# Four mixers on one core: the last row statistics in two parts, eigenvector products inside the last slots, and a denser second pass

## What was changed

`PACE` of pass two goes from two halves in five steps to four in nine, which makes 28 of 25. The last row statistics are taken in two parts of 32 matrices; the first part joins the list of halves. The transpose of Z and the two products for `U` and `UT` move into TensorE's slots 30 and 31, into bank 7, and their evictions into parts 5 and 7 of `vectors`. ScalarE normalises the last mixer's groups 0 and 1 in slots 30 and 31, and takes the second root after the first pair's copies. Odd groups of the last mixer use banks 5, 4, 6 and 7 in place of 4, 5, 6 and 7.

```diff
-PACE = ((3, (2,)), (5, (2, 4)))
+PACE = ((3, (2,)), (9, (2, 4, 6, 8)))
...
-    return halves + [("stats_1", 5)]
+        if k == NG + NG // 2 + 2:
+            halves.append(("stats_2", 5))
+        if k == NG + NG // 2:
+            halves.append(("stats_1", 5))
+    return halves + [("stats_1", 6)]
...
-COLUMNS = {1: slice(0, B), 2: slice(0, B), 3: slice(0, B // 2), 4: slice(B // 2, B), 5: slice(0, B)}
+COLUMNS = {1: slice(0, B), 2: slice(0, B), 3: slice(0, B // 2), 4: slice(B // 2, B), 5: slice(0, B // 2), 6: slice(B // 2, B)}
...
+        def last_bank(g, n):
+            return bank[(5, 4, 6, 7)[n] if g % 2 else n]
...
# ScalarE
+                if S == GROUPS - 2:
+                    e.wait_ge(ln_rdy, 5)
+                if GROUPS - 2 <= S < GROUPS:
+                    ln(S + 2 - GROUPS, r_h)
...
-            root(5)
-            e.wait_ge(ln_rdy, 5)
...
+                if 2 * it == NG // 2:
+                    e.wait_ge(ln_rdy, 6)
                 for g in pair:
-                    ln(g, r_h)
+                    if it:
+                        ln(g, r_h)
                 for g in pair:
                     e.wait_ge(r_s0, g + 1)
-                    copy(T[g % 2][1], bank[4 * (g % 2)], r_a)
+                    copy(T[g % 2][1], last_bank(g, 0), r_a)
+                if not it:
+                    root(6)
...
# TensorE
+                if S == GROUPS - 2:
+                    e.wait_ge(z_rdy, 1)
+                    e.transpose(bank[7][:, 0:P], Z[:, :], ident[:, :]).then_inc(z_ps, 1)
+                if S == GROUPS - 1:
+                    e.wait_ge(y_rdy, 1)
+                    mm(bank[7][:, ds(P, P)], QT[:, :], Y[:, :]).then_inc(u_ps, 1)
+                    mm(bank[7][:, ds(2 * P, P)], Y[:, :], QT[:, :]).then_inc(u_ps, 1)
...
-            e.wait_ge(z_rdy, 1)
-            e.transpose(bank[2][:, 0:P], Z[:, :], ident[:, :]).then_inc(z_ps, 1)
-            e.wait_ge(y_rdy, 1)
-            mm(bank[3][:, 0:P], QT[:, :], Y[:, :]).then_inc(u_ps, 1)
-            mm(bank[6][:, 0:P], Y[:, :], QT[:, :]).then_inc(u_ps, 1)
...
+                    if g == 1:
+                        e.wait_ge(q_x, NG)
...
# VectorE
                     TS(Z[:, :], Zn[:, :], c("sign"), None, ALU.mult).then_inc(z_rdy, 1)
+                    e.wait_ge(z_ps, 1)
+                    e.tensor_copy(out=Y[:, :], in_=bank[7][:, 0:P]).then_inc(y_rdy, 1)
+
+                if part == 7:
+                    e.wait_ge(u_ps, 2)
+                    e.tensor_copy(out=U[:, :], in_=bank[7][:, ds(P, P)]).then_inc(u_sb, 1)
+                    e.tensor_copy(out=UT[:, :], in_=bank[7][:, ds(2 * P, P)]).then_inc(u_sb, 1)
...
-            stats_2(5)
-            for part in range(VECTORS, 6):
-                vectors(part)
-            e.wait_ge(z_ps, 1)
-            e.tensor_copy(out=Y[:, :], in_=bank[2][:, 0:P]).then_inc(y_rdy, 1)
-            e.wait_ge(u_ps, 2)
-            e.tensor_copy(out=U[:, :], in_=bank[3][:, 0:P]).then_inc(u_sb, 1)
-            e.tensor_copy(out=UT[:, :], in_=bank[6][:, 0:P]).then_inc(u_sb, 1)
+            stats_2(6)
```

More of the change, by code:

```diff
@@ L201, in needs @@
     return h
-for _n in (3, 4):
+for _n in (3, 4, 5):
     ROOTS_AFTER[max(S for S in SLOTS if needs(S) <= HALF.index(("stats_1", _n)) + 1)] = _n
@@ L609, in _ @@
                     e.activation(sg[n % 2][:, 0:w], prod[:, 0:w], ACT.Sign).then_inc(sgn_ready, 1)
-            root(5)
-            e.wait_ge(ln_rdy, 5)
             for it in range(NG // 2):
                 pair = (2 * it, 2 * it + 1)
+                if 2 * it == NG // 2:
+                    e.wait_ge(ln_rdy, 6)
                 for g in pair:
-                    ln(g, r_h)
+                    if it:
+                        ln(g, r_h)
                 for g in pair:
                     e.wait_ge(r_s0, g + 1)
-                    copy(T[g % 2][1], bank[4 * (g % 2)], r_a)
+                    copy(T[g % 2][1], last_bank(g, 0), r_a)
+                if not it:
+                    root(6)
                 for g in pair:
                     e.wait_ge(r_s1, g + 1)
-                    e.activation(T[g % 2][2][:, :], bank[4 * (g % 2) + 1][:, :], ACT.Relu, bias=l3b1[:, 0:1]).then_inc(r_hid, 1)
+                    e.activation(T[g % 2][2][:, :], last_bank(g, 1)[:, :], ACT.Relu, bias=l3b1[:, 0:1]).then_inc(r_hid, 1)
         @blk.tensor
@@ L851, in _ @@
                     e.wait_ge(r_h, g + 1)
-                    each(bank[4 * (g % 2)], part(T[g % 2][0]), whole(U)).then_inc(r_s0, 1)
+                    each(last_bank(g, 0), part(T[g % 2][0]), whole(U)).then_inc(r_s0, 1)
                 for g in pair:
                     e.wait_ge(r_a, g + 1)
-                    mm(bank[4 * (g % 2) + 1][:, :], l3w1[:, :], T[g % 2][1][:, :]).then_inc(r_s1, 1)
+                    if g == 1:
+                        e.wait_ge(q_x, NG)
+                    mm(last_bank(g, 1)[:, :], l3w1[:, :], T[g % 2][1][:, :]).then_inc(r_s1, 1)
                 for g in pair:
                     e.wait_ge(r_hid, g + 1)
-                    each(bank[4 * (g % 2) + 2], part(T[g % 2][2]), whole(l3w2)).then_inc(r_s2, 1)
+                    each(last_bank(g, 2), part(T[g % 2][2]), whole(l3w2)).then_inc(r_s2, 1)
                 for g in pair:
@@ L862, in _ @@
                         e.wait_ge(r_out, g - 1)
-                    mm(bank[4 * (g % 2) + 3][:, :], UT[:, :], T[g % 2][3][:, :]).then_inc(r_s3, 1)
+                    mm(last_bank(g, 3)[:, :], UT[:, :], T[g % 2][3][:, :]).then_inc(r_s3, 1)
         @blk.vector
@@ L1352, in _ @@
                     e.wait_ge(r_s2, g + 1)
-                    TT(half4(T[g % 2][3]), half4(bank[4 * (g % 2) + 2]), b2rep[:, :].unsqueeze(1).to_broadcast([P, GB, P]), ALU.add).then_inc(r_o2, 1)
+                    TT(half4(T[g % 2][3]), half4(last_bank(g, 2)), b2rep[:, :].unsqueeze(1).to_broadcast([P, GB, P]), ALU.add).then_inc(r_o2, 1)
                 for g in pair:
@@ L1357, in _ @@
                         e.wait_ge(out_done[g % 2], 16 * (g // 2))
-                    TT(half4(T[g % 2][5]), half4(bank[4 * (g % 2) + 3]), X[:, ds(g * GB, GB), :], ALU.add).then_inc(r_out, 1)
+                    TT(half4(T[g % 2][5]), half4(last_bank(g, 3)), X[:, ds(g * GB, GB), :], ALU.add).then_inc(r_out, 1)
 def kernel(x, adj, L0_gnn_Wg0, L0_gnn_bg0, L0_gnn_Wg1, L0_gnn_bg1, L0_gnn_Wih, L0_gnn_Whh, L0_gnn_bih, L0_gnn_bhh,
```

## The computation

```python
h = relu(layernorm(x)); x = x + L0(h)   # two graph products, then four small LSTMs
h = relu(layernorm(x)); x = x + L1(h)   # graph attention
h = relu(layernorm(x)); x = x + L2(h)   # masked attention
h = relu(layernorm(x)); x = x + L3(h)   # spectral mixer

def L3(features, A, W1, b1, W2, b2):
    deg = sum(A, 0) + sum(A, 1) - diagonal(A)
    d = where(deg > 0, rsqrt(deg), 0)
    L_norm = d[:, None] * (diag(deg) - A) * d[None, :]
    _, U = eigh(L_norm)
    agg = einsum('mn,bnd->bmd', U.T, features)
    out = relu(agg @ W1 + b1) @ W2 + b2
    return einsum('nm,bmd->bnd', U, out)
```

## The kernel as it stood

| | before |
|---|---|
| time, median of 3 (lowest to highest) | 985.03 us (984.87 to 987.29) |
| the profiled execution: time, span | 983.8 us, 981.8 us |
| TensorE busy | 843.4 us (86%) |
| VectorE busy | 766.3 us (78%) |
| ScalarE busy | 501.8 us (51%) |
| GpSimd busy | 183.0 us (19%) |
| normalisation `T<-X,nbias,rstd` on ScalarE | 256 instructions, mean 487 ns |
| TensorE busy, granted clock, 888 to 908 us | 19.21 of 20 us, 1.00 |
| TensorE busy, granted clock, 908 to 918 us | 2.02 of 10 us, 0.59 |
| TensorE busy, granted clock, 918 to 926 us | 8.00 of 8 us, 0.87 |

### Profiler output for the unedited kernel

One profiled execution on the slowest core, in us unless ns is written; L12 is line 12 of the kernel. 1 busy time (PEld: TensorE's weight loads), 2 busy tenths in 40 slices (PEclk: granted clock), 3 DMA queues, 4 the chain that ended last, 5 costly groups with the idle time before them and its releaser, 6 DMA issues.

```text
span 981.8 us, 14114 instructions
## 1 busy us (share of the span) xinstructions
PE 843.4 (86%) x4056; PEld 556.2 (57%) x4062; DVE 766.3 (78%) x3143; ACT 501.8 (51%) x1103; POOL 183.0 (19%) x444
## 2 busy tenths in 40 slices
PE   4579988889999999899999997499964988799698
PEld 3468774444444566566554555467743666577465
DVE  6877777888888878888888888959989999858433
ACT  0037765554444334434434332268853776676575
POOL 2111111111111111111112120002122332470000
PEclk9999999999999989999999999789995999999799
DMA  8000000000000000000000000000000000000022
GB/s 290 0 1 1 2 1 1 1 1 1 1 1 1 1 1 1 1 0 1 1 1 0 1 1 0 1 1 1 1 1 1 1 1 1 1 1 1 21 71 80
DMA packets 13971, 12.19 MB, mean 12 GB/s; under 512 B 1091, under 2 KB 10822, under 8 KB 13894
## 3 DMA queue, kind: packets, MB, share of 16 engines
q1 hardware_dynamic: 10704, 8.46, 2.6%
q10 hardware_dynamic: 3190, 2.84, 0.9%
HBM read 7.10 MB, written 4.19 MB: 12 GB/s over the span
## 4 chain that ended last, share of the span: by engine, by line
issue 47%; PE 23%; DVE 18%; POOL 9%; ACT 2%; POOLq 0%; DVEq 0%; ACTq 0%
PE bank L628 21%; POOL col_root L407 7%; DVE tt L868 3%; DVE stat L876 2%; DVE HT L868 2%; DVE X L869 2%; PE bank L638 2%; POOL XI L411 2%; DVE uu L868 1%; DVE X L868 1%; DVE sm L996 1%; ACT T L576 0%; ACT T L501 0%; DVE dm L868 0%; DVE compare L868 0%
## 5 line engine op out<-in xcount | busy, mean ns | idle before, releaser
L545 ACT ACTIVATE G<-bank,bias 128x512 f32<-128x512 f32 (+1 forms) x252 | 158.5, 636 | 235.1 <-PE bank L628 197.3
L628 PE MATMUL bank<-HT,wih 128*128 128x512 f32 (+1 forms) x504 | 250.2, 582 | 0.5 <-ACT HT L531 0.5
L407 POOL TENSOR_TENSOR col_root<-sa,neg_half 128x1 f32<-128x1 f32 x126 | 79.3, 629 | 485.4 <-DVE sa L870 485.4
L628 PEld LDWEIGHTS bank<-VI 128*128 128x128 f32 x506 | 95.0, 202 | 120.5 <-DVE VI L868 58.1
L628 PE MATMUL bank<-H,whh 128*128 128x512 f32 (+1 forms) x288 | 136.3, 555 | 2.6 <-DVE H L868 2.6
L628 PE MATMUL bank<-VI 128*128 128x129 f32 (+63 forms) x506 | 95.8, 273 | 22.3 <-DVE VI L868 22.1
L505 ACT COPY T<-bank 128x512 f32<-128x512 f32 x128 | 75.1, 586 | 64.8 <-PE bank L628 39.5
L501 ACT ACTIVATE T<-X,nbias,rstd 128x128 f32<-128x128 f32 x256 | 104.7, 487 | 6.7 <-DVE nbias L869 6.7
L628 PEld LDWEIGHTS bank<-XI,A 128*128 128x128 f32 x252 | 41.1, 201 | 89.7 <-DVE A L869 87.8
L628 PEld LDWEIGHTS bank<-HT,wih 128*128 128x128 f32 x504 | 80.6, 194 | 9.9 <-issue 4.0
L638 PE MATMUL bank<-ident,T 128*128 128x128 f32 x256 | 39.9, 279 | 40.6 <-ACT T L576 31.9
(11 more groups left out here) (340 smaller groups left out, 1612.2 us busy)
## 6 DMA issues: line engine op xcount, KB each, us to landing
out_x<-T SPq DMA_DIRECT2D x16, 256.0 KB, 2.3
wih<-in_WihT ACTq DMA_DIRECT2D x1, 1024.0 KB
whh<-in_WhhT ACTq DMA_DIRECT2D x1, 1024.0 KB
qkvT<-in_WqkvT ACTq DMA_DIRECT2D x1, 192.0 KB
wg<-in_Wg ACTq DMA_DIRECT2D x2, 64.0 KB
l3w<-in_L3W ACTq DMA_DIRECT2D x2, 64.0 KB
adj<-in_adj SPq DMA_DIRECT2D x1, 64.0 KB, 2.0
adjT<-in_adjT ACTq DMA_DIRECT2D x1, 64.0 KB
```

The costliest lines, as they stand in the source:

```text
L407: e.tensor_tensor(out=col["root"][:, :], in0=sa[:, 0:1], in1=neg_half[:, :], op=ALU.pow).then_inc(root_ready, 1)
L545: e.activation(G[x.h][:, gate, 0:n], gate_bank(k)[:, 0:n], ACT.Tanh if gate == 2 else ACT.Sigmoid, bias=bias[:, 4 * (x.p - 1) + gate:4 * ( ...
L628: mm = lambda out, l, r, start=True, stop=True: e.matmul(out, l, r, start=start, stop=stop)
```

## Timing with the edit

New time over old: 1.0065, so slower.

| | before | after |
|---|---|---|
| time, median of 4 | 985.72 us | 992.1 us |
| ratio after to before, 95% interval | | 1.0065 [1.0047, 1.0083] |
| profiled execution: span | 981.8 us | 990.3 us |
| pass two (its grid `M` to the last row ahead of GpSimd's factorisation) | 116.17 us | 126.45 us |
| GpSimd's start to the end of Z | 57.00 us | 55.94 us |

The kernel got slower by 6.4 us. In the profiled executions pass two began at 733.41 and at 735.03 us; the code ahead of it is the same, so the stages are counted from there: 248.4 us before and 255.3 after, 6.9 more. Pass two lost 10.3, the rest won 3.4 back.

What follows compares the result with a forecast made beforehand. The prediction took a serial chain from pass two's end through GpSimd, VectorE, TensorE and the last mixer to bound the kernel. Z 3.2 us later less 1.7 behind it gave +1.5 us: 986.5 us, between 983.0 and 989.8.

Steps and rivals of the forecast that it cites:

- What bounds: From pass two's end, a serial chain GpSimd, VectorE, TensorE, last mixer sets the end; the loop of slots does not bound.
- delay it by about 5.1 us: Pass two: three more halves, formerly hidden after GpSimd's start, now stand ahead of it and delay it about 5.1 us.
- The prediction's rival: Pass two: inserted halves fill gaps of its recurrence and cost little, about 981.5 us; faster by over 0.3% had chance 0.17.
- a first pair without the low clock: Last mixer's first pair of groups: it loses its slow start; counted as a gain in the 981.5 us case.
- The slack ahead of the eigenvector parts: Between GpSimd's factorisation and VectorE's use of it: a result formerly taken up at 887.29 comes at about 891.0, 3.7 later.
- the 0.5 hoped for: VectorE's steps from GpSimd's result to the signed vectors: perhaps 0.5 us won back, so Z comes about 3.2 us later.
- The tail: Between Z and the last mixer's first product: 8.9 us in place of 10.6, 1.7 less, with slots 31 and 32 following Z.
- 1.6 us for transpose and products: Behind Z on TensorE: the transpose and eigenvector products were counted at 1.6 us within the 8.9 us.
- The first pair: Last mixer's first pair of groups: loses its slow start but waits for the second root and its table load; called even.
- pass two's term: Pass two: three more halves ahead of GpSimd's start, priced as a delay of about 5.1 us.

## Review

### Why the prediction was wrong

The forecast was 986.5 us, 1.5 more than before, as likely as not within 0.3%; measured were 992.1 us beside 985.72, 6.4 more and outside the range given.

- **What bounds.** The prediction put the end on a chain: pass two, GpSimd's factorisation, the eigenvector parts on VectorE, U, the last mixer. That was right for the kernel as changed: GpSimd took 36.3 us before and 36.5 after, and VectorE waited for it 5.26 and 4.33 us after the change. Before, VectorE's loop of halves was the later one by a little: it took up GpSimd's last result 1.4 us after GpSimd had ended (887.29 and 885.88).
- **The step that failed: "delay it by about 5.1 us".** The prediction priced the three halves (a group's scores or output, put between the steps of the recurrence) that moved into pass two by their own work, which lay mostly hidden behind GpSimd before. This work is real, 5.15 us, but pass two, and with it the start of the factorisation, took 10.3 us longer (126.45 in place of 116.17). The other half is contention: a different pace puts other halves beside GpSimd's table and product operations, whose places are chosen by position in the list and not by kind. Three more of them (nine of twelve in place of six) met VectorE operations on two tensors in SBUF, and those stood still for some 1.7 us each. The stretch at these places rose from 9.1 to 14.2 us. Rows that showed it lay in the timeline of before (`tt` 2.01 us at 824.04, 0.29 at 826.49), and the prediction did not ask what ran beside them.
- **Shown by runs.** The main cause of the measured outcome is the denser pass two, 28 halves in place of 25: it took 10.3 us longer, about half by the halves' exposed work and half by standing still beside GpSimd. The pace alone on the kernel before made pass two 10.2 us longer and the kernel slower, 993.44 us beside 985.74. The whole change with the old pace took 983.45. The whole change, pace included, with GpSimd's operations released beside output halves took 982.6 us: the stretch fell from 14.2 to 4.2 us and pass two by 9.47. The halves' part is worked out, not isolated: with the stretch taken off, pass two takes 107.1 us before, and 112.3 and 112.8 with the denser pace and either choice of releases.
- **The other side.** The prediction's rival, that the inserted halves fill gaps of the recurrence and cost little, falls with the same numbers. Its price of 981.5 us does not come out of the rows either: 985.03 less 1.7 for the tail and 1.44 for a first pair without the low clock (3.39 less 1.95) is 981.9.
- **The slack ahead of the eigenvector parts.** Forecast: of the delay, 1.9 us is won back up to Z. Measured: 1.1 (55.94 in place of 57.00). VectorE took up GpSimd's result 0.1 us after its end in place of 1.4, but GpSimd took 0.15 longer, and the 0.5 hoped for in the steps from there to Z did not come (19.37 us, 19.29 before).
- **The tail.** Forecast: 1.7 us less between Z and the last mixer's first product. Measured: 2.0 (8.60 in place of 10.62), although TensorE stood 5.3 us in slot 30, waiting for Z. The mechanism, that the last two slots now follow Z, held; that the size came so near is partly luck. The sum had 1.6 us for transpose and products, which no row shown gives (after the change the transpose took TensorE 0.48 us and the two products 0.61), and nothing for the lower clock behind the wait.
- **The first pair.** Forecast even; measured 0.3 us less.

With pass two's term at 10.3 the forecast's own sum gives 991.7 us (986.5 + 5.2), close to the measured time; the smaller misses, 0.8 too much won back ahead of Z and 0.6 too little behind it, nearly cancel.

The Trainium skill, page "SBUF — State Buffer", section on the two separate sides of SBUF, says that VectorE operations with two SBUF inputs and GpSimd operations that read SBUF exclude each other for a whole instruction, and whichever comes second is blocked. This case's traces agree: `tt` of two SBUF tiles took 2.00 us in place of 0.29 when it followed into a GpSimd product of 2.35 us, and the half with an operand in PSUM took its usual 1.13 us beside one of 2.36.

### What to carry to other kernels

Before moving filler work from a loop into a stage, look at what that loop hides behind: a loop that shows idle time may wait inside a longer chain on another engine, and then filler in it is nearly free (here 5.15 us of it cost 1.1), while the same filler ahead of the chain's start is paid in full. Where two engines are interleaved by position in a list, a change of pace re-pairs them; list which operation stands beside which, by kind. An operation that takes several times its usual duration in a trace (here 2.00 us in place of 0.29) can be a wait that no wait list shows.

### What the runs showed of the hardware

The exclusion of VectorE and GpSimd shows as a longer duration of the VectorE row, not as idle time: no wait of VectorE on another engine in pass two is longer than 1.0 us in any of these traces, and yet 14.2 us of its busy time in the changed kernel was standing still at the nine places. Reductions (0.69 us from PSUM, 0.42 from SBUF), row statistics with one input (0.87 for four) and operations with one PSUM operand (1.13 for four) ran at their usual length beside GpSimd. Two inputs are not needed, though: `m`, 128 x 2 values changed in place by an operation with a single tensor as input, took 1.96 us behind a GpSimd product that ran from 844.82 to 847.16, and 0.17 with GpSimd idle. VectorE's timeline of the changed kernel, with the reduction ahead of it:

```profile
817.88 0.17 DVE L1204 TENSOR_SCALAR m<-m 128x2 uint32<-128x2 uint32 x1
...
844.77 0.42 DVE L1203 TENSOR_REDUCE m<-HT 128x2 f32<-128x256 f32 x1
845.23 1.96 DVE L1204 TENSOR_SCALAR m<-m 128x2 uint32<-128x2 uint32 x1
```

TensorE's clock fell with TensorE's wait for Z. TensorE had stood idle for 5.3 us, and the granted clock was 0.52 in the 4.4 us that followed (about 1.2 of 2.4 GHz) and 1.00 behind them; four transposes took 1.06 us in place of 0.60. The view by stretches of the changed kernel, with busy time and count of TensorE, its weight loads, VectorE, ScalarE and GpSimd, then the granted clock, DMA share and GB/s:

```profile
917.40:921.80 4.40, 4.33 (x17) 3.01 (x17) 0.39 (x3) 2.11 (x6) 0.00 (x0) 0.52 0.00 0
921.80:930.00 8.20, 7.73 (x47) 5.10 (x45) 6.14 (x26) 4.54 (x14) 0.00 (x0) 1.00 0.00 0
```

In the kernel before, a low clock fell on the last mixer's first products: the granted clock was 0.58 from 917.20 to 920.60, and the first sixteen took 3.39 us, after the change 1.95. The change moved the slow stretch from there into the last attention slots; what it cost there was not measured by itself.
